# A recommender tower's start-up: four one-hot pieces on ScalarE, another staging place for table 8, and a new order of the first splits, reads and turns

**Profile.** How to read it: one execution, slowest core, us unless ns; L and a number is a source line. 1 busy time by engine, 2 the same in 40 slices (tenths; PEclk the granted TensorE clock), 3 DMA queues, 4 the chain that set the end, 5 groups by cost and what they waited for, 6 DMA issues and landing times.

```text
span 359.3 us, 14834 instructions
## 1 busy us (share of the span) xinstructions
PE 334.0 (93%) x6392; PEld 321.0 (89%) x6392; DVE 266.8 (74%) x551; ACT 143.9 (40%) x296; POOL 252.5 (70%) x263
## 2 busy tenths in 40 slices
PE   6889768899999999999999999999999999999977
PEld 6779658799889998899889998899889998899976
DVE  5999889567878788677868778677868778676552
ACT  2327642433326253433326244343326244343642
POOL 6777787777677777777777777777777777777200
PEclk9999998899999999999999999999999999999999
DMA  6999842243224232243214132243214232122000
GB/s 164 254 248 252 273 155 63 62 138 111 60 51 139 58 104 67 55 140 109 67 51 137 53 109 67 54 143 104 71 52 135 55 109 67 51 55 54 22 0 3
DMA packets 14785, 35.58 MB, mean 99 GB/s; under 512 B 5465, under 2 KB 6617, under 8 KB 14769
## 3 DMA queue, kind: packets, MB, share of 16 engines
q0 software_dynamic: 8192, 16.79, 17.6%
q1 hardware_dynamic: 6576, 18.57, 17.4%
HBM read 35.34 MB, written 0.01 MB: 98 GB/s over the span
## 4 chain that ended last, share of the span: by engine, by line
PE 78%; DMA 7%; DVE 6%; issue 5%; ACT 2%; SPq 2%; DVEq 0%
PE ps L612 37%; PE ps L677 13%; PE ps L637 7%; PE ps L632 6%; PE ps L662 6%; PE ps L633 6%; DMA x_cols<-tbl_dram 4%; DVE onehot L464 3%; DMA gram_or_hidden<-w_pairs_dram 2%; DMA gram_or_hidden<-tbl_dram 1%; PE ps L703 1%; SPq L207 1%; DVE x_cols L472 1%; DVE hot_lo L433 1%; PE ps L753 1%
## 5 line engine op out<-in xcount | busy, mean ns | idle before, releaser
L267 POOL DMA_INDIRECT cold_rows<-tbl_dram,index x256 | 251.7, 983 | 82.0 <-issue 75.9
L464 DVE TENSOR_SCALAR onehot<-hot_index,row_number 125x512 fp32r<-125x512 int32 x320 | 166.5, 520 | 19.7 <-DMA hot_index<-hot_ids_dram 3.2
L612 PE MATMUL ps<-onehot,hot_hi 125*128 125x256 f32 x640 | 161.3, 291 | 6.7 <-ACT x_cols L333 3.2
L612 PE MATMUL ps<-onehot,hot_lo 125*128 125x256 f32 x640 | 157.8, 285 | 0.0
L612 PEld LDWEIGHTS ps<-onehot,hot_hi 125*128 125x128 f32 x640 | 123.8, 193 | 8.7 <-DVE hot_lo L433 3.8
L612 PEld LDWEIGHTS ps<-onehot,hot_lo 125*128 125x128 f32 x640 | 124.0, 194 | 0.0
L333 ACT ACTIVATE x_cols<-ps 128x512 f32<-128x512 f32 x40 | 49.3, 1232 | 41.7 <-PE ps L612 39.4
L677 PE MATMUL ps<-x_cols 128*26 128x26 f32 x4096 | 51.3, 193 | 11.6 <-issue 4.9
L677 PEld LDWEIGHTS ps<-x_cols 128*26 128x26 f32 x4096 | 43.2, 103 | 20.7 <-issue 17.8
L342 ACT ACTIVATE x_cols<-ps 128x512 f32<-128x512 f32 x33 | 38.4, 1273 | 35.8 <-PE ps L662 35.8
L472 DVE COPY x_cols<-ps 128x512 f32<-128x512 f32 x31 | 35.1, 1226 | 7.8 <-PE ps L662 7.8
(11 more groups left out here) (65 smaller groups left out, 294.0 us busy)
## 6 DMA issues: line engine op xcount, KB each, us to landing
hot_index<-hot_ids_dram SPq DMA_DIRECT2D x7, 768.0 KB
cold_rows<-tbl_dram,index POOLq DMA_INDIRECT x256, 2.5
hot_index<-hot_ids_dram SPq DMA_DIRECT2D x7, 512.0 KB, 4.1
pairs_or_weighed<-tbl_dram SPq DMA_DIRECT2D x3, 448.0 KB
gram_or_hidden<-tbl_dram SPq DMA_DIRECT2D x3, 448.0 KB
hot_index<-hot_ids_dram SPq DMA_DIRECT2D x5, 256.0 KB, 12.3
dense_rows<-dense_dram SPq DMA_DIRECT2D x8, 128.0 KB
cold_rows<-tbl_dram SPq DMA_DIRECT2D x2, 448.0 KB
```

The source lines that it names most:

```text
L267: pool.indirect_dma_start(cold_rows[:, h, slot, :], None, tables[COLD[slot]], bass.IndirectOffsetOnAxis(ap=index[:, i, at:at + 1], axis=0) ...
L464: done = dve.tensor_scalar(onehot[:, g % RING, e].rearrange("p t b -> p (t b)"), both, row_number[0:HOT_ROWS, c:c + 1], None, ALU.is_equal)
L612: done = pe.matmul(o, part[:, 2 * a + t, c, :], onehot[:, g % RING, e, t, :], start=c == 0 and part is hot_hi, stop=c == HOT_CHUNKS - 1 an ...
```

**Timings so far.**

| what | value |
|---|---|
| median of 3 runs | 362.17 us (361.91 to 363.71) |
| the profiled execution's own time | 361.13 us, span 359.3 us |
| TensorE (PE) busy | 334.0 us, 93% of the span |
| VectorE (DVE) busy | 266.8 us, 74% |
| ScalarE (ACT) busy | 143.9 us, 40% |
| GpSimd (POOL) busy | 252.5 us, 70% |
| PE busy from 36 to 46 us | 6.77 of 10 us |
| PE busy from 50 to 66 us | 10.47 of 16 us |
| PE busy from 66 to 100 us | 33.54 of 34 us |
| mean busy share of the DMA engines, 16 to 26 us | full (1.05 as computed from packets) |

**Reference program.**

```python
e = jnp.stack([tbl_f[ids[:, f]] for f in range(26)], axis=1)        # 2048 x 26 x 128
combined = jnp.concatenate([dense[:, None, :], e], axis=1)          # 27 rows
inter = jnp.einsum('bfd,bgd->bfg', combined, combined)[:, IU0, IU1] # 351 pairs
h = jnp.concatenate([dense, inter, dense], axis=1)
h = jnp.maximum(h @ W_top1 + b_top1, 0.0)    # 607 -> 512
h = jnp.maximum(h @ W_top2 + b_top2, 0.0)    # 512 -> 256
y = h @ W_top3                               # 256 -> 1
```

**Patch.** Pieces 3, 7, 11 and 15 of the first supertile are made by ScalarE, as relu(1 - |id - row number|), two operations for each chunk. Table 8 is staged in the part of `hot_index` that held the ids of tables 0 to 3, and table 9 in table 6's place. VectorE's order is changed: it makes pieces 16 to 19 between the low parts of tables 8 and 9. TensorE reads the last couple one table after the other. The layer weights are requested once all ten tables are split. In the first supertile VectorE turns the first Gram block ahead of the dense weights' work, which is also moved.

```diff
+ACT_PIECES = [3, 7, 11, 15]
-SPLIT_AHEAD = [0, 0, 0, 0, 0, 0, 1, 2, 7, 8]
+SPLIT_AHEAD = [0, 0, 0, 0, 0, 0, 1, 2, 0, 7]
+def dve_pieces(n, g, first):
+    if first:
+        return g + 1 - sum(p <= g for p in ACT_PIECES)
+    return n * PIECES + g + 1 - len(ACT_PIECES)
...
-        staged += in_turn + in_turn
+        used_index = hot_index[0:HOT_ROWS, 0:4, :].rearrange("p t b -> p (t b)").bitcast(f32)
+        staged += in_turn + [used_index, in_turn[0]]
...
             def load_hot_ids(n, part):
-                sp.wait_ge(onehot_ready, (n - 1) * PIECES + (EARLY_PIECES, PIECES)[part])
+                last_piece = (EARLY_PIECES, PIECES)[part] - 1
+                sp.wait_ge(onehot_ready, dve_pieces(n - 1, last_piece, n == 1))
+                if n == 1 and part == 0:
+                    sp.wait_ge(lo_ready, 9)
+                if n == 1:
+                    sp.wait_ge(act_onehot_ready, sum(p <= last_piece for p in ACT_PIECES))
...
             def load_table(t):
+                if t == 8:
+                    sp.wait_ge(onehot_ready, dve_pieces(0, 2 * PIECES_OF_COUPLE - 1, True))
+                    sp.wait_ge(act_onehot_ready, 2)
...
-            sp.wait_ge(lo_ready, len(HOT) - 1)
+            sp.wait_ge(lo_ready, len(HOT))
             sp.dma_start(w2_staged, w_2).then_inc(weights_staged[0], 16)
-            sp.wait_ge(lo_ready, len(HOT))
...
+            def make_onehot(g):          # ScalarE
+                a, k = divmod(g, PIECES_OF_COUPLE)
...
+                both = hot_index[0:HOT_ROWS, 2 * a:2 * a + 2, :].rearrange("p t b -> p (t b)")
+                for e in range(PIECE_CHUNKS):
+                    c = k * PIECE_CHUNKS + e
+                    act.activation(onehot[:, g % RING, e].rearrange("p t b -> p (t b)"), both, ACT.Abs,
+                                   bias=minus_row_number[0:HOT_ROWS, c:c + 1]).then_inc(distance_ready, 1)
+                for e in range(PIECE_CHUNKS):
+                    act.wait_ge(distance_ready, ACT_PIECES.index(g) * PIECE_CHUNKS + e + 1)
+                    place = onehot[:, g % RING, e].rearrange("p t b -> p (t b)")
+                    done = act.activation(place, place.bitcast(f32), ACT.Relu, scale=-1.0,
+                                          bias=ones[0:HOT_ROWS, 0:1])
+                done.then_inc(act_onehot_ready, 1)
...
                 store_cold(i, N_COLD, N_COLD + 2, last=last)
+                if first:
+                    split_high(2)
...
-            for t in range(6):
-                split_table(t)
+            act.wait_ge(ones_ready, 1)
+            for a in range(3):
+                split_table(2 * a)
+                split_table(2 * a + 1)
+                make_onehot(ACT_PIECES[a])
...
             store_hot(0, 2, True)
+            make_onehot(ACT_PIECES[3])
             split_table(8)
...
             split_high(0)
             split_high(1)
-            split_high(2)
...
                 onehots(4)               # VectorE, supertile
                 if first:
-                    split_low_weights(2)
+                    turn_gram(0)
...
-                onehots(5, 6)
-                turn_gram(0)
+                onehots(5)
+                if first:
+                    store_cold(i, 1, last)
+                    dve.wait_ge(weights_staged[2], 16)
+                    dve.tensor_tensor(wd_staged[:, 0, :], wd_staged[:, 0, :], wd_staged[:, 1, :],
+                                      ALU.add).then_inc(wd_summed, 1)
+                onehots(6)
+                if not first:
+                    turn_gram(0)
...
                 onehots(7)
-                if not last:
+                if first:
+                    split_low_weights(2)
+                elif not last:
                     store_cold(i, 1, last)
...
             make_onehot(0, True, 0, 1, 2)
             split_low(0)
-            make_onehot(0, True, 3)
             split_low(1)
             make_onehot(0, True, 4, 5)
             split_low(2)
             make_onehot(0, True, 6)
-            for t in range(3, 6):
-                split_low(t)
-                make_onehot(0, True, 2 * t + 1, 2 * t + 2)
+            split_low(3)
+            make_onehot(0, True, 8)
+            split_low(4)
+            make_onehot(0, True, 9, 10)
+            split_low(5)
+            make_onehot(0, True, 12)
             split_low(6)
             make_onehot(0, True, 13)
             split_low(7)
-            make_onehot(0, True, 14, 15, 16)
+            make_onehot(0, True, 14)
             split_low(8)
-            make_onehot(0, True, 17)
+            make_onehot(0, True, 16, 17, 18, 19)
             split_low(9)
-            make_onehot(0, True, 18, 19)
             store_cold_bank(0, 3)
...
-            dve.wait_ge(weights_staged[2], 16)
-            dve.tensor_tensor(wd_staged[:, 0, :], wd_staged[:, 0, :], wd_staged[:, 1, :],
-                              ALU.add).then_inc(wd_summed, 1)
...
+            def read_last_couple():
+                pe.wait_ge(onehot_ready, dve_pieces(0, PIECES - 1, True))
+                for t in range(2):
+                    pe.wait_ge(lo_ready, len(HOT) - 1 + t)
+                    o = ps[:, couple_banks(COUPLES - 1, True), 0:SUPER][:, t, :]
+                    for g in range(PIECES - PIECES_OF_COUPLE, PIECES):
...
+                        if t == 1:
+                            done.then_inc(hot_read, 1)
...
             keep_busy(4, 0)
-            read_couple(4)
+            read_last_couple()
```

More of the change, by code:

```diff
@@ L99, in build @@
         row_number = sb("row_number", [128, HOT_CHUNKS])
+        minus_row_number = sb("minus_row_number", [128, HOT_CHUNKS])
         row_number_int = sb("row_number_int", [128, HOT_CHUNKS], i32)
@@ L163, in build @@
         onehot_ready = sem("onehot_ready")
+        distance_ready, act_onehot_ready = sem("distance_ready"), sem("act_onehot_ready")
         first_chunk_ready = sem("first_chunk_ready")
@@ L333, in store_hot @@
                 act.activation(*hot_store(a, first), ACT.Copy).then_inc(hot_stored, 1)
+            def make_onehot(g):
+                a, k = divmod(g, PIECES_OF_COUPLE)
+                act.wait_ge(row_number_ready, 2)
+                act.wait_ge(first_hot_ids_loaded[a], 16)
+                if g >= RING:
+                    act.wait_ge(hot_read, g - RING + 1)
+                both = hot_index[0:HOT_ROWS, 2 * a:2 * a + 2, :].rearrange("p t b -> p (t b)")
[9 more added lines that the diff above has]
+                done.then_inc(act_onehot_ready, 1)
             def split_table(t):
@@ L455, in make_onehot @@
                     if g or not first:
-                        dve.wait_ge(onehot_ready, n * PIECES + g)
+                        dve.wait_ge(onehot_ready, dve_pieces(n, g, first) - 1)
                     both = hot_index[0:HOT_ROWS, 2 * a:2 * a + 2, :].rearrange("p t b -> p (t b)")
@@ L461, in make_onehot @@
                         if e:
-                            dve.wait_ge(first_chunk_ready, n * PIECES + g + 1)
+                            dve.wait_ge(first_chunk_ready, dve_pieces(n, g, first))
                         done = dve.tensor_scalar(onehot[:, g % RING, e].rearrange("p t b -> p (t b)"), both,
@@ L557, in _ @@
             dve.wait_ge(row_number_ready, 1)
+            dve.tensor_scalar(minus_row_number[:, :], row_number[:, :], -1.0, None, ALU.mult).then_inc(row_number_ready, 1)
             make_onehot(0, True, 0, 1, 2)
             split_low(0)
-            make_onehot(0, True, 3)
             split_low(1)
@@ L605, in read_hot @@
                         pe.wait_ge(lo_ready, 2 * a + 2)
-                    pe.wait_ge(onehot_ready, n * PIECES + g + 1)
+                    if first and g in ACT_PIECES:
+                        pe.wait_ge(act_onehot_ready, ACT_PIECES.index(g) + 1)
+                    else:
+                        pe.wait_ge(onehot_ready, dve_pieces(n, g, first))
                     for e in range(PIECE_CHUNKS):
@@ L615, in read_hot @@
                     done.then_inc(hot_read, 1)
+            def read_last_couple():
[4 more added lines that the diff above has]
+                    for g in range(PIECES - PIECES_OF_COUPLE, PIECES):
+                        for e in range(PIECE_CHUNKS):
+                            c = g % PIECES_OF_COUPLE * PIECE_CHUNKS + e
+                            for part in (hot_hi, hot_lo):
+                                done = pe.matmul(o, part[:, len(HOT) - 2 + t, c, :], onehot[:, g % RING, e, t, :],
+                                                 start=c == 0 and part is hot_hi,
+                                                 stop=c == HOT_CHUNKS - 1 and part is hot_lo)
+                        if t == 1:
+                            done.then_inc(hot_read, 1)
             def keep_busy(a, table):
```

**After the run.** New time over old: 1.0065, so slower.

The changed kernel took 363.75 us, the median of 15 executions (361.76 to 365.78), the kernel before 361.55 us beside it (360.05 to 363.71). The ratio is 1.0065, with a 95% interval of 1.0044 to 1.0086: a small loss of some 2.3 us, clear of the noise. The profiled execution of the changed kernel took 362.78 us with a span of 361.0 us, against 361.13 and 359.3 us.

What follows compares the result with a forecast made beforehand. Start-up until about 66 us was taken to bound the kernel, TensorE being nearly always busy afterwards. Freed VectorE time against later couple and weights left a loss of 0 to 1 us: 362.4 us, range 359.8 to 364.8.

Steps and rivals of the forecast that it cites:

- its three chances: Whole kernel against the kernel before: faster by over 0.5% 0.29, within 0.5% 0.46, slower by over 0.5% 0.25.
- Its sum: Start-up terms added up to the second block at about 60.7 us instead of 60.47, a loss of 0 to 1 us.
- a delay of the start-up: Until about 66 us: the moment TensorE gets through the start-up moves the kernel's end nearly one for one.
- the second block: TensorE, after the first Gram turn: starts at about 60.7 us instead of 60.47.
- A piece: ScalarE, first supertile: 2.5 us for each one-hot piece, two 0.63 us operations per chunk; the fourth fills the gap before table 8.
- Table 8's high part: ScalarE: still begins at about 34.5 us instead of 34.34, as table 8 comes earlier.
- The four pieces: VectorE, after splitting table 8: 4.8 us, ending near 41.5 us, so the last couple starts about 1.2 us later.
- Reading the last couple one table after the other: TensorE, last couple: hides the last split, table 9's low part at about 42.6 us, but not the pieces.
- The pair weights' high part: ScalarE: comes at 50.5 us instead of 47.23, the weights being requested near 42.7 us, after the last split.
- the first Gram turn: VectorE, first supertile: less work ahead of it, so it begins near 56 us, where it was, 56.11.
- The strongest way to the other side: Weights landed by 48 us: first Gram turn near 54 us, TensorE gains some 2 us, 360.2 us; no separate chance given.

**Why the prediction was right or wrong.**

The main cause of the loss is the last couple of tables in the first supertile: its four one-hot pieces were put behind the low part of table 8, which had to wait for the table to land. TensorE waited 3.81 us for them, started at 42.53 us instead of 40.13, and then read the couple at a mean clock of 0.70, in 5.65 us instead of 4.0. With two of the four pieces made ahead of that low part, and nothing else changed, the ratio to the kernel before fell from 1.0065 to 1.0008, and to 1.0011 with the weights held back beside it; the late pieces put alone into the kernel before gave 1.0048. How the loss divides between the late start and the clock is not shown: keeping TensorE busy through the wait brought the couple back to 4.1 us, but the whole kernel only to 1.0052, within the noise of 1.0065.

The prediction forecast 362.4 us, no change that counts, in a range of 359.8 to 364.8. The measured 363.75 us lies in the range, but 0.65% above the kernel before and so over its bound of 0.5% for "no change"; a loss above that bound had the lowest of its three chances, 0.25. Its sum leaned to a loss of 0 to 1 us, and 2.3 us were measured. Step by step:

- The prediction held that behind 66 us TensorE is nearly always busy with work that the change leaves alone, so that a delay of the start-up goes to the end nearly one for one. The work was the same, its speed was not. In the two profiled executions the kernel before ran 8.1 us behind the second block at a clock of 0.79, the changed one at 1.00, so 2.8 us of delay at 68.7 us had become 1.3 us at 100 us. That is luck of these two executions as far as is known: the mean granted clock of a whole execution went from 0.976 to 0.995 in the kernel before and from 0.976 to 0.991 in the changed one.
- A piece was to cost ScalarE 2.5 us and fill just the gap in front of table 8. Right: it took 2.5 us, and 0.56 us of waiting were left.
- Table 8's high part was still to begin at about 34.5 us, because the table comes earlier. It began at 35.32 us. The step took the table for landed and ScalarE for the limit; the limit was the transfer. Requested 9.5 us earlier, the table landed about one us later. From 16 to 26 us the DMA engines were full in both kernels, at 251 and 247 GB/s, and what SyncE had requested ahead of table 8 adds up to 5.67 MB (five times 256 KB of ids, eight tables of 500 KB, 256 KB besides). By 30.0 us its queue had moved 5.64 MB in the kernel before and 5.71 MB in the changed one. The page "DMA: Bandwidth & Descriptors" of the Trainium skill (section Queues, rings and completion order) says that on each DMA engine a ring's descriptors are consumed in order; these bytes agree. So the early request had its turn at about 30 us, when the other kernel only made it, and earlier staging bought nothing here. Why the table then took 5.3 us instead of 4.3 is open.
- The four pieces were to take 4.8 us and end near 41.5 us, so that the last couple starts 1.2 us late. They took 4.92 us, but ended at 42.4, as they began 0.8 us later than reckoned; the couple was 2.4 us late. This is the first mis-sized term.
- The second is one that the sum left out: the clock. TensorE's gap ahead of the couple grew from 1.87 to 3.81 us. Behind the short one the next 32 matmuls ran at 1.00, behind the long one at a mean of 0.70, which costs 1.6 us. With matmuls in the gap whose results nobody reads, the couple took 4.1 us at 1.00. The page "TensorE: Matmul & The Clock Gate" of the Trainium skill (section Why this matters for your kernels) warns of idle gaps between bursts of matmuls, since they bring the half clock; by that rule, the trace of the changed kernel agrees. But in one execution with two pieces made first, the slowest of its kernel, the couple ran at 0.70 behind a gap of 1.98 us, so these runs don't tell from which length on a gap costs the clock.
- Reading the last couple one table after the other was to hide the split of table 9 but not the pieces. Right: the split began at 42.40 us and ended at 43.6, before TensorE had read table 8. The sum set that end against the 38.80 us at which the same split had begun before.
- The pair weights' high part was to come at 50.5 us and the first Gram turn near 56 us, so that the second block starts near 60.7 us. The high part came at 51.51, the turn at 57.49 and the block at 63.70 us. Here the path was read wrongly: the sum went along VectorE and the weights, and let the late couple end nowhere, but the turn waited for TensorE, whose first block ran 3.9 us late. With the pair weights requested 8 us earlier the turn waited 1.95 us for TensorE and the ratio stayed at 1.0075.
- The strongest way to the other side, weights landed by 48 us, did not happen: ScalarE got the pair weights at 51.5 us.

So the sum had the right sign and less than half of the size. That the time still fell into the range owes something to luck, since two omissions partly cancel in the traces: some 2.8 us too much delay at the couple (2.4 + 1.6 where 1.2 was reckoned), and 1.7 us given back by the clock further on.

**What to carry to other kernels.**

When work is moved off an engine, ask what the engine does with the time: here it stood for 2.67 us in front of a table, while pieces that it could have made were ordered behind it. Price a wait of TensorE by its length and by the speed of what follows; a couple that started 2.4 us later, behind 1.9 us more of waiting, cost 3.9 us at the next supertile's first lookup. And where the transfers are full, an earlier request brings nothing earlier: look at what stands ahead of it in the queue. Last, work taken off an engine is worth something only where that engine is waited for; here the best order with four pieces less on VectorE was no faster than the kernel before.

**What the runs showed of the hardware.**

The clock after the long wait shows in more than one trace. In the three kernels in whose traces TensorE waited over 3 us for the last couple (the changed one, the one with early pair weights and the one with the late couple alone) the mean granted clock over 37 executions was 0.9829. In the kernel before and the two with pieces made first it was 0.9860 over 76, and with matmuls in the gap 0.9879 over 12. An estimate from the first two means: 0.0032 of some 361 us, 1.1 us, so about half of the 2.3 us may be clock. Within each kernel, too, the executions with the lower clock are the slower ones in the main (in the changed kernel 361.76 us at 0.991, 365.78 at 0.981).

Not expected was that the later low-clock stretch comes and goes. Behind the second block the granted clock was 0.79 for 8 us in the traces of the kernel before and of the one with the late couple alone, 0.83 in that of the one with pieces first and weights held back, and 1.00 in those of the changed kernel, the one with matmuls in the gap, the one with early pair weights and the one with two pieces first. TensorE's last wait inside that block, 1.70, 1.45 and 1.77 us against 1.28, 1.25, 1.26 and 1.59, does not tell them apart, so why it falls in some is open. It need not belong to the kernel: each of these is one execution, and the mean clock differs as much between executions of one kernel. It is worth 1.7 us, as much as the whole difference in span.
